# Attention and expert layers without a meeting of the engines between phases

## The diff under test

The three calls of `next_phase` in each engine's program go, with their semaphores. Four waits take their place: TensorE waits for the last copies out of PSUM (`out_taken`) ahead of attention 1 and for the copied weights (`wt_copied`) ahead of experts 0, ScalarE and GpSimd wait for the biases. The context of batch 0 for layer 1 is loaded by SyncE ahead of the tiles of experts 0, no longer among the loads of `results`.

```diff
--- before.py
+++ after.py
@@ -345,7 +345,6 @@
             return d
 
         S = [att_sems(0), att_sems(1)]
-        phase = [sem(f"phase{i}") for i in range(3)]
 
 
 
@@ -727,6 +726,8 @@
                                               w_exp[:, k // E, k % E, c * P:(c + 1) * P], ident[:])
                 ins.then_inc(Z[0]["wt_done"], 1)
 
+            if n == 1:
+                pe.wait_ge(Z[0]["out_taken"], SLOTS)
             for g in layer.span:
                 if n == 0 and g == A_V + 1:
                     late_tensor(pe)
@@ -789,6 +790,8 @@
                         act.wait_ge(z["mrow_in"][u % 2], 32 * (u // 2))
                     nc.scalar.copy(max_rows[:, u % 2, :], misc_bf[0:MAX_PARTS * HH, 0:NQ]).then_inc(z["job_taken"], 1)
 
+            if n == 1:
+                act.wait_ge(bias_in, 16 * 7)
             for g in layer.span:
 
                 u = layer.unit(g, P_O)
@@ -1170,6 +1173,7 @@
                             in_=t_rows[:, par, t, :], in_offset=None).then_inc(z["scattered"][par], 16)
 
             if n == 1:
+                pool.wait_ge(bias_in, 16 * 7)
                 nc.gpsimd.tensor_copy(bias_v[:, 1, :].rearrange("p (g f r) -> p f g r", f=2, r=2 * HD),
                                       bias_raw[:].rearrange("p (f g r) -> p f g r", f=2, r=2 * HD)).then_inc(bias_set, 1)
             for g in layer.span:
@@ -1259,6 +1263,9 @@
             sp.wait_ge(S[n]["scattered"][1], 16 * 2 * TT // (1 if n == 0 else 2))
             if n == 1:
                 sp.wait_ge(S[n]["scattered"][0], 16 * TT)
+            if n == 0:
+                sp.dma_start(ctx_sb[:], a["ctx_1024"][0].rearrange("(t p) c -> p t c", p=P)
+                             ).then_inc(S[1]["ctx_in"], 16)
             sp.wait_ge(z["placed"], 2)
             src = rows_in.rearrange("(s p) c -> p s c", p=P)
 
@@ -1286,13 +1293,7 @@
                     sp.dma_start(y_all[:, QT * (2 * b + k):QT * (2 * b + k + 1), :],
                                  results[first:first + NQ].rearrange("(t p) c -> p t c", p=P)
                                  ).then_inc(z["result_in"][b], 16)
-                if n == 0 and b == 0:
-
-                    sp.dma_start(ctx_sb[:], a["ctx_1024"][0].rearrange("(t p) c -> p t c", p=P)
-                                 ).then_inc(S[1]["ctx_in"], 16)
-            if n == 0:
-                sp.wait_ge(bias_in, 16 * 7)
-            else:
+            if n == 1:
                 for b in range(0, B, 2):
                     sp.wait_ge(z["mixed"], 4 * (b + 2))
                     sp.dma_start(x_tiles(out)[:, QT * b:QT * b + 4, :], x_all[:, QT * b:QT * b + 4, :]
@@ -1353,7 +1354,8 @@
         def ffn_tensor(pe, n):
             z = Z[n]
             pe.wait_ge(w_exp_in, 16 * W_EXP_DMAS[n])
-
+            if n == 0:
+                pe.wait_ge(z["wt_copied"], 3 * E)
             pe.wait_ge(z["placed"], 2)
 
             def emit(blk):
@@ -1552,42 +1554,28 @@
                 for b in range(B):
                     mix(dve, n, b)
 
-        def next_phase(eng, k):
-
-            eng.drain().then_inc(phase[k], 1)
-            eng.wait_ge(phase[k], 5)
-
...
         @block.tensor
         def _(pe):
             start_tensor(pe)
             att_tensor(pe, L[0])
-            next_phase(pe, 0)
             ffn_tensor(pe, 0)
-            next_phase(pe, 1)
             att_tensor(pe, L[1])
-            next_phase(pe, 2)
             ffn_tensor(pe, 1)
 
 
```

More of the change, by code:

```diff
@@ L1563, in _ @@
             att_sync(sp, L[0])
-            next_phase(sp, 0)
             ffn_sync(sp, 0)
-            next_phase(sp, 1)
             att_sync(sp, L[1])
-            next_phase(sp, 2)
             ffn_sync(sp, 1)
@@ L1574, in _ @@
             att_gpsimd(pool, L[0])
-            next_phase(pool, 0)
             ffn_gpsimd(pool, 0)
-            next_phase(pool, 1)
             att_gpsimd(pool, L[1])
-            next_phase(pool, 2)
             ffn_gpsimd(pool, 1)
@@ L1585, in _ @@
             att_scalar(act, L[0])
-            next_phase(act, 0)
             ffn_scalar(act, 0)
-            next_phase(act, 1)
             att_scalar(act, L[1])
-            next_phase(act, 2)
             ffn_scalar(act, 1)
@@ L1598, in _ @@
             route(dve, 0, 0)
-            next_phase(dve, 0)
             ffn_vector(dve, 0)
-            next_phase(dve, 1)
             att_vector(dve, L[1])
             route(dve, 1, 0)
-            next_phase(dve, 2)
             ffn_vector(dve, 1)
```

## The computation

```python
x = x + differential_attention(layernorm(x), ctx)   # L0_xattn: two softmaxes, 16 heads of 8
x = x + experts_top2(layernorm(x))                  # L0_ffn: silu(x@w1.T)*(x@w3.T) @ w2.T, 8 experts
x = x + attention(layernorm(x), ctx)                # L1_xattn: with biases, 16 heads of 8
x = x + experts_top2(layernorm(x))                  # L1_ffn: weights already in the layout of use
# x: (8, 256, 128) float32, ctx: (8, 512, 128)
```

## Where the time went without the edit

| | |
|---|---|
| times of three runs | 1130.48, 1134.33, 1128.99 us |
| profiled execution: its own time, its span | 1133.24 us, 1131.4 us |
| busy: PE, DVE, ACT, POOL | 85%, 68%, 54%, 37% |
| granted TensorE clock, 40 slices of 28.3 us, in tenths | 9999999999999999986999975599999996699997 |
| DMA from issue to landing: `w_exp<-results` (L1286; `y_all` lies in `w_exp`), `ctx_sb` | 3.0 us, 2.8 us (medians) |
| issue of the first context of layer 1 (L1291), on SyncE | 0.38 us, at 665.70 us |
| end of the last tile's copy (L1525) in experts 0 | 661.43 us |
| `mix` of batches 1 to 7 (L545 x28), on VectorE | 677.37 to 688.80 us |
| first row maximum of attention 1 (L911), on VectorE | 692.38 us |

### Its profile

How to read it: one execution, slowest core, us unless ns; L and a number is a source line. 1 busy time by engine, 2 the same in 40 slices (tenths; PEclk the granted TensorE clock), 3 DMA queues, 4 the chain that set the end, 5 groups by cost and what they waited for, 6 DMA issues and landing times.

```text
span 1131.4 us, 22742 instructions
## 1 busy us (share of the span) xinstructions
PE 963.6 (85%) x7545; PEld 442.2 (39%) x7545; DVE 764.2 (68%) x2058; ACT 614.9 (54%) x897; POOL 413.6 (37%) x674
## 2 busy tenths in 40 slices
PE   4899999999999999874999947899999994499992
PEld 2133333333333333352666622233333332266662
DVE  4878788888888888435444438778899965444444
ACT  2167777777777777761333321377777672233331
POOL 5234444444434341331222224224455435122221
PEclk9999999999999999986999975599999996699997
DMA  4155452222222212110111133112444200111114
GB/s 125 47 153 155 111 142 61 86 60 83 64 81 62 82 53 63 54 48 24 44 38 39 41 105 94 41 53 67 102 114 103 81 12 29 27 40 41 41 37 123
DMA packets 82468, 79.98 MB, mean 71 GB/s; under 512 B 10604, under 2 KB 74324, under 8 KB 82356
## 3 DMA queue, kind: packets, MB, share of 16 engines
q1 hardware_dynamic: 70948, 45.38, 15.3%
q0 software_dynamic: 11408, 33.15, 9.7%
HBM read 28.09 MB, written 21.60 MB: 44 GB/s over the span
## 4 chain that ended last, share of the span: by engine, by line
PE 57%; DVE 26%; issue 7%; ACT 3%; SPq 2%; DMA 2%; POOLq 2%; POOL 1%; ACTq 0%; DVEq 0%
DVE row_max L911 18%; PE ps L1379 13%; PE ps L699 10%; PE ps L713 10%; PE ps L687 6%; PE ps L1401 4%; PE ps L1390 3%; PE ps L626 2%; POOLq L1557 2%; ACT s_act L1344 2%; DVE x_all L545 1%; PE ps L635 1%; PE ps L632 1%; DVE xn L974 1%; SPq L1286 1%
## 5 line engine op out<-in xcount | busy, mean ns | idle before, releaser
L911 DVE TENSOR_REDUCE row_max<-ps 128x1 f32<-128x512 f32 x768 | 494.9, 682 | 113.0 <-PE ps L699 110.0
L805 ACT ACTIVATE probs<-ps 128x1024 f32<-128x1024 f32 x384 | 390.5, 1024 | 129.1 <-PE ps L687 123.9
L699 PE MATMUL ps<-stack 62*128 62x512 bf16 x768 | 239.3, 407 | 48.4 <-DVE row_max L911 41.6
L713 PE MATMUL ps<-probs,vpad 128*32 128x256 f32 x3072 | 251.7, 397 | 1.1 <-ACT outT L799 0.9
L1379 PE MATMUL ps<-w_exp,s_rowsT 128*128 x312 | 155.8, 623 | 6.4 <-ACT s_act L1344 4.0
L687 PE MATMUL ps<-stack 64*128 64x256 bf16 x1536 | 154.2, 279 | 2.8 <-DMA stack<-max_rows 2.8
L1315 POOL DMA_INDIRECT results<-s_out,s_place x78 | 74.7, 957 | 220.7 <-DVE s_dest L1537 169.0
L1338 ACT COPY s_hidT<-ps 128x512 f32<-128x512 f32 x78 | 45.6, 585 | 161.8 <-PE ps L1390 161.8
L699 PEld LDWEIGHTS ps<-stack 62*128 62x128 bf16 x768 | 63.2, 95 | 161.3 <-DVE row_max L911 126.2
L1525 DVE COPY s_out<-ps 128x128 f32<-128x128 f32 x78 | 22.7, 291 | 138.3 <-PE ps L1401 138.3
L687 PEld LDWEIGHTS ps<-stack 64*128 64x128 bf16 x1536 | 44.7, 95 | 163.9 <-issue 101.0
(11 more groups left out here) (199 smaller groups left out, 985.6 us busy)
## 6 DMA issues: line engine op xcount, KB each, us to landing
stack<-parts SPq DMA_DIRECT2D x96, 128.0 KB, 3.4
rows_in<-zero_rows POOLq DMA_DIRECT2D x21, 520.0 KB, 4.4
w_exp<-in_L_ffn_w_dram POOLq DMA_DIRECT2D x40, 256.0 KB, 3.5
stack<-parts SPq DMA_DIRECT2D x48, 192.0 KB, 3.9
stack<-parts SPq DMA_DIRECT2D x96, 64.0 KB, 3.7
s_rows<-rows_in SPq DMA_DIRECT2D x78, 65.0 KB, 1.8
ctx_sb<-in_ctx_dram SPq DMA_DIRECT2D x16, 256.0 KB, 2.8
w_exp<-results SPq DMA_DIRECT2D x32, 128.0 KB, 3.0
```

What stands on the lines that cost most here:

```text
L699: nc.tensor.matmul(maxs[f], rows[:, NK + t * P:NK + (t + 1) * P], rows[:, 0:NK], start=True, stop=True).then_inc(z["mx_ready"], 1)
L713: ins = nc.tensor.matmul(oacc[32 * i:32 * i + 32, col, :], vpad[:, col, pp, kt, i, :], probs[:, p % 4, i, :], start=(s == 0), stop=(s % 8 ...
L805: nc.scalar.activation(probs[:, g % 4], score[g % 2], ACT.Exp, scale=SCALE).then_inc(z["exp_done"], 1)
L911: nc.vector.tensor_reduce(row_max[:, c % 2, t, 4 * f + h:4 * f + h + 1], maxs[f], axis=AX.X, op=ALU.max, negate=True).then_inc(z["mx_taken ...
```

## On the chip

New time over old: 0.990, so faster.

The changed kernel takes 1119.44 us (median of 8 runs, 1116.96 to 1125.33) against 1130.38 us for the kernel before (8 runs, 1128.69 to 1135.22): 10.94 us less. The ratio is 0.990 with a 95% interval of 0.9881 to 0.9919, so it is faster by about 1%. The profiled execution of the changed kernel took 1119.23 us (span 1117.5 us); that of before 1133.24 us (span 1131.4 us), 2.9 us above its own median. The two traces therefore differ by 13.9 us, more than the medians do, and it matters which stretches the difference lies in.

What follows compares the result with a forecast made beforehand. The change was taken to act only at the three boundaries, where all engines stand for a meeting on the path. Gains of 1.9 + 5.6 + 3.25 = 10.75 us off 1130.48 gave 1119.7 us, range 1114 to 1125.5 us.

Steps and rivals of the forecast that it cites:

- First and third boundary: Attention to experts: SyncE needs only the last scatter's landing, not GpSimd's drain; counted gains of 1.9 and 3.25 us.
- Second boundary: Experts 0 to attention 1: VectorE's first mix needs two loads, not all sixteen, so it begins 5.6 us earlier.
- The context's place: First boundary: context load ahead of the tiles takes off 0.38 us for issue, an estimated 0.3 us for slower landing.
- The other half: Second boundary: TensorE does context and keys early, so queries and keys are not behind VectorE; no separate size.
- The feared case: TensorE, early keys then idle: half clock some 28 us longer, may cost 14 us, about 1134 us; chance of slower 0.02.

## Afterwards

### Why the prediction was right, and where a term was off

The main cause of the 10.94 us is that the engines no longer stand at three boundaries for something the data do not need. With only the second meeting taken out the kernel took 1126.06 us, with only the first and third taken out 1125.37 us, against 1131.05 us before; in the traces the second boundary became 5.8 us shorter in the one kernel, the first and third together 5.2 us in the other, and with all three meetings taken out the three boundaries became 11.4 us shorter.

**First and third boundary (from attention to experts): GpSimd's drain.** The prediction said that the meeting ends with GpSimd's drain, long after the last scatter has landed, and that SyncE needs the landing only; it counted 1.9 us and 3.25 us. Measured in the traces: 2.06 us and 3.13 us. That it is the drain and not the meeting was shown by keeping the meetings and replacing the drains by a wait for the landed scatter: the release then came 2.37 and 2.43 us after the scatter's issue, in place of 4.90 and 5.63 us, and the kernel took 1125.14 us. The estimate of 2.35 us for a scatter came from the trace of before and held. The Trainium skill, on its page "DMA: Bandwidth & Descriptors", in the section on the anatomy of a DMA that GpSimd issues, puts the fixed cost of such a transfer at about 2 us, most of it the confirmation that the data have landed. The trace agrees: the 2.37 us here, counted from the start of the issue and with the moving of the data in it, lie a little above that.

**Second boundary (from experts 0 to attention 1): a wait for all loads where two were needed.** The prediction said that VectorE stands until SyncE has issued sixteen loads, although batch 0 needs two, and counted 5.6 us. Measured: 6.24 us. The mechanism held: with this one meeting put back, VectorE's release came from SyncE again, 8.5 us after the first load's issue. The size was off by 0.6 us, in one term: the prediction took 3.0 us for the landing of the second load, the median of the whole kernel; in the changed kernel it was about 2.4 us, the chain of waits showing 2.34 us of it, and 2.46 us in the kernel with only this meeting taken out. The seven later batches were never waited for, as predicted: the 28 mixes ran in 10.18 us, and were 11.4 us before. That is no further gain, since the two normalizing instructions ahead of them took 1.85 us in place of 0.60 us; from the first mix to the first row maximum it is 18.8 us in the changed kernel and 18.9 us before.

**The context's place.** This was the weak step. The prediction charged 0.7 us to the first boundary for it, 0.38 us for the issue of the load and an estimated 0.3 us for a slower landing of the first tile, and said that with early keys the queries and keys are not behind VectorE. With the context put back at its old place and the meetings still gone the first boundary was 0.3 us shorter; with the first meeting kept and the context ahead of the tiles it was 0.6 us longer than before. So the charge was right in sign and too large. No row gave its 0.3 us; in the traces the first tile took 2.01 us from its load's issue to its transpose in the changed kernel and 1.89 us before, 0.12 us more.

The other half held as it was worded, but left out the other side of it. In the changed kernel VectorE came to the first row maximum without a wait for TensorE, and with the late context it waited 0.66 us there. Yet the second boundary was 0.6 us shorter with the late context. With the keys ready early, a subtraction on GpSimd starts just ahead of VectorE's normalization of batch 1, whose two instructions then took 1.84 us; with the late context they took 0.60 us. The kernel before paid these 1.84 us too, so they are not a cost of the change but a gain that it did not take.

**The sum.** 1.9 + 5.6 + 3.25 = 10.75 us predicted, 11.43 us in the boundaries of the two traces, 10.94 us in the medians. That the forecast of 1119.7 us and the median of 1119.44 us lie 0.3 us apart is luck: the runs of the changed kernel alone spread over 8.4 us, and the boundaries gave 0.7 us more than was forecast. The spans of the two profiled runs differ by 13.9 us; the rest, 2.5 us, lies in stretches between the boundaries, most of it where the granted clock was higher in the changed kernel's execution (attention 1: 1.00 against 0.83 in one stretch of 10 us). That dip comes and goes among kernels with and without the meetings: three traces with it took 273.5 to 273.7 us for this part of attention 1, three without it 272.0 to 272.6 us. That is why the spans are not the measure here.

**The feared case** was that TensorE, doing a little early and then standing idle, would stay at half clock for longer. It did fall to 0.50, between 662 and 663 us in both traces, and rose again some 37 us behind the first row maximum in the changed kernel and 39 us before, at about 720.5 and 731 us. The half-clock stretch lasted about 58 us in place of 68 us: it became shorter and not longer.

### What to carry to other kernels

A meeting of engines costs what its last arrival takes beyond the data that the next phase needs first; read that from the releaser of the idle time on both sides, and replace the meeting by the waits of single buffers. GpSimd's drain ended 2.5 and 3.2 us later here than the semaphore of the DMA that it had issued, so wait on the semaphore. Loading early for an engine off the path gained nothing by itself here, and what it set going early fell on the engine that was on the path.

### What the runs showed that was not expected

GpSimd's drain ended 2.5 and 3.2 us after its last indirect DMA had landed by the semaphore (release at 4.90 and 5.63 us after the issue, against 2.37 and 2.43 us without the drain). What it waits for in that time no run here shows.

VectorE instructions that met a GpSimd one took three times as long: the two `xn` instructions (the normalization of a batch) took 1.84 us together beside a subtraction on GpSimd that began 0.06 us earlier, and 0.60 us when it began later. The Trainium skill, on its page "SBUF — State Buffer", in the section "SBUF: two separate sides", says that the two engines share one pair of ports and that, for instructions that need the pair, whichever begins first holds it for its whole length while the other is blocked. The trace agrees: 1.24 us were added, and the subtraction took 1.15 us.

Behind the first boundary TensorE's clock rose sooner. From the first up-projection (the first product of a tile with its expert's weights) to the second tile's product on VectorE it took 7.98 us in both kernels that kept the first meeting with its drain, and 7.17 to 7.41 us in the four without that drain. Four to six microseconds behind the start of the first up-projection the granted clock was 0.69 in those two and 0.98 to 1.00 in the four. In the pair of the kernel before and the changed one this is 0.68 us of the 0.78 us by which experts 0 became shorter, where the prediction had taken the experts as unchanged; why the clock rose sooner was not tried.
